# A mixture-of-experts kernel on one Trainium2 core: expert weights in one DMA of 128 rows in place of five

## The chip, the cores and the metric

The kernel runs as one launch on one core of a Trainium2 chip. The metric is the device time of an execution in microseconds. Three executions of the kernel before took 876.63, 877.82 and 879.81 us; the median is 877.82. One more execution was recorded by the hardware profiler, and all rows below are from it.

## The reference

There are 2048 tokens (4 x 512) of width 512. Two gated residual blocks follow each other; `x` is added to what each gives.

```python
def _layernorm(x, axis=-1, eps=1e-05): ...
# block 1: e = min(clip(token id, 0, 24999) // 6250, 3) of each token; ctx is ctx_2048, (4, 512, 512)
n = _layernorm(x)
x = x + tanh(g_xattn[0]) * ((silu(n @ ctx[e].T) * (n @ ctx[e].T)) @ ctx[e].T)
# block 2: 32 experts, the 8 best of each token
n = _layernorm(x)
scores = softmax(n @ wg.T)
weights, idx = top_k(scores, 8);  weights = weights / sum(weights)
for each token t and each of its 8 experts e:
    h = silu(n[t] @ w1[e]) * (n[t] @ v1[e])          # w1, v1: (32, 512, 192)
    out[t] += weight[t, e] * (h @ w2[e])             # w2: (32, 192, 512)
x = x + tanh(g_ffn[0]) * out
```

Everything is float32 at the interface.

## The kernel before

The program has four stages on one core.

*Preparation.* SP loads the four context matrices (1 MB each, L345) and then the weights of experts 0 and 1; TensorE transposes the contexts (L633).

*Block 1.* Tokens are sorted by their expert into 19 tiles of 128. For each tile GpSimd gathers rows of `x` (L398), VectorE takes their statistics (L955), and two matrix products with the context follow. The sum goes to `out` by scatter, and its normalized, split form with the gates to the tensor `table` in HBM.

*Sorting.* The 2048 x 8 pairs of token and expert are sorted into tiles of 128 that belong to one expert each; 148 tiles are run here.

*The expert stage.* For each tile t GpSimd gathers 128 rows of `table` (2176 bytes each, `gather_h`, L462) into one of four buffers, which lie in the space of `xg`. TensorE transposes the tile (`transpose_h`, L770), multiplies it with w1 and v1 side by side (`up`, L661: 12 matmuls, since each operand is kept as a high and a low half), transposes the hidden tile (L791) and multiplies it with w2 (`down`, L801 to L806). ScalarE and VectorE move results out of PSUM in between; ScalarE copies y into `ysb`, which lies in `cstage`, and GpSimd adds its rows to `out` in HBM by an accumulating scatter (`add_rows`, L475). The tiles are software-pipelined: in step t TensorE runs `up` of t, transposes t+2 and runs `down` of t-2. GpSimd issues, in one fixed order, the gather of t+4 and then the scatter of t-3. A scatter waits for the landing of earlier ones wherever two could touch the same row; the first four wait for all before them.

*The weights.* An expert's weights take 2560 floats on each of 128 partitions (`WEXP`): for each of the four blocks of 128 input rows the 192 columns of w1 and the 192 of v1, then rows 0 to 127 of w2, and then its rows 128 to 191, which stand twice, on partitions 0 to 63 and 64 to 127. SP loads them in `weights` into one of two stages `wst`; ScalarE (`split_high`, L562) and VectorE (`split_low`, L1140) split them into bfloat16 halves in `wsp`, which has four slots. The split of expert e+1 runs beside the first tile of expert e. When VectorE is through with a stage, SP loads the next expert but one into it: it waits until the load before has landed (`s_win`) and the stage is split (`s_wlo`). The order of all this is written out by hand; no scheduler moves instructions.

`s_win` counts landed DMAs of weights, 16 for each DMA; L356 to L360 are the five DMAs of a load, and L370 is SP's wait before one.

Of the kernel before, what the change touches and what calls it, by code (L numbers as in the profile page):

```python
# [25 lines left out]
P = 128  # L26
B, S, D = 4, 512, 512
T = B * S
TP = T // P
KD = D // P  # L30
# [5 lines left out]
E, K, F = 32, 8, 192  # L36
# [9 lines left out]
GU = 2 * F  # L46
# [3 lines left out]
F2 = F - P  # L50
# [31 lines left out]

def program(nc, x, itok, ctx4, g_x, g_f, wg, w1, v1, w2, out):
    table = nc.dram_tensor("table", (NR, ROW // 2), U32).ap()
# [3 lines left out]
    with ExitStack() as ctx:  # L88
# [131 lines left out]
        wst = sb("wst", [P, 2, WEXP])  # L220
# [53 lines left out]
        dyn = bass.ds  # L274
# [63 lines left out]
        def _(sp):  # L338
# [14 lines left out]
            def weights(e, stage):  # L353
                st13 = wst[:, stage, 0:KD * GU].rearrange("p (k n) -> p k n", k=KD)
                at = KD * GU
                sp.dma_start(st13[:, :, 0:F], w1[dyn(e, 1)].rearrange("a (k p) f -> p (a k) f", p=P)).then_inc(s_win, 16)  # L356
                sp.dma_start(st13[:, :, F:GU], v1[dyn(e, 1)].rearrange("a (k p) f -> p (a k) f", p=P)).then_inc(s_win, 16)
                sp.dma_start(wst[:, stage, at:at + D], w2[dyn(e, 1), 0:P].rearrange("a f d -> (a f) d")).then_inc(s_win, 16)
                for h in range(2):
                    sp.dma_start(wst[h * F2:(h + 1) * F2, stage, at + D:at + 2 * D],  # L360
                                 w2[dyn(e, 1), P:F].rearrange("a f d -> (a f) d")).then_inc(s_win, 16)

            weights(0, 0)
            sp.wait_ge(s_win, 80)
            weights(1, 1)
            with sp.Fori(1, E // 2) as i:
                for h in range(2):

                    sp.wait_ge(s_win, i * 160 + 80 * h)
                    sp.wait_ge(s_wlo, i * (2 * WPART) + WPART * (h - 1))  # L370
                    weights(i * 2 + h, h)
            sp.wait_ge(s_win, 80 * E)

# [123 lines left out]
        def _(act):  # L497
# [60 lines left out]
            def split_high(e, n):  # L558

                act.wait_ge(s_win, e * 80 + 80)  # L560
                at = slice(n * WP, (n + 1) * WP)
                act.activation(wsp[:, dyn(e % SLOTS, 1), 0, at], wst[:, dyn(e % 2, 1), at], ACT.Copy).then_inc(s_whi, 1)  # L562
# [636 lines left out]

_INS = ["x", "itok_BxS_13_99985", "ctx_2048", "g_xattn", "g_ffn", "L0_ffn_wg", "L0_ffn_w1", "L0_ffn_v1", "L0_ffn_w2"]  # L1200

# [15 lines left out]
```

## Time and profile before

| | |
|---|---|
| median of three executions | 877.82 us (876.63 to 879.81) |
| the profiled execution | 876.29 us, of it 874.5 in the span from first to last instruction |
| TensorE matmuls | 760.9 us busy, 87% of the span |
| VectorE, GpSimd, ScalarE | 601.7, 540.6 and 438.8 us busy |
| DMA queue of SP (q1: loads) | 46400 packets, 46.76 MB, 16.1% of 16 engines over the span |
| DMA queue of GpSimd (q0: gathers and scatters) | 38272 packets, 97.20 MB, 52.2% |

All DMAs, whoever issues them, are carried out by the same 16 DMA engines. The share of a queue is the time that its packets took, over 16 engines and the span or stretch. The preparation fills the first 32 us, block 1 lasts to about 211 us, sorting to about 290, and the expert stage from there to the end.

### The profile page before, as it was taken

The numbers are of one execution on the slowest core, as the hardware profiler recorded it, in microseconds if no ns is written. First come the engines' busy times: TensorE is split into PE (matmuls) and PEld (weight loads), VectorE is DVE, ScalarE is ACT, GpSimd is POOL, SyncE is SP. The second block draws the span as 40 slices with busy tenths as digits, with TensorE's granted clock in tenths as the row PEclk, the third lists the DMA queues.
The fourth block names the chain that finished last, engine by engine and source line by source line (L and its number), as shares of the span: only waits on it lengthen the run. The fifth ranks groups of instructions, "written<-read, shape, count | busy, mean of one in ns | idle before, by whom it ended". The sixth has DMA issues, their size and how long they took to land.

```text
span 874.5 us, 25317 instructions
## 1 busy us (share of the span) xinstructions
PE 760.9 (87%) x5408; PEld 465.6 (53%) x5409; DVE 601.7 (69%) x2068; ACT 438.8 (50%) x1097; POOL 540.6 (62%) x495
## 2 busy tenths in 40 slices
PE   4698889885567788999999999999999999999991
PEld 4454545454223455555665666666666656656660
DVE  8568888887989555676666666667666766776650
ACT  3565465554595344454454544445455544544430
POOL 1567777777000438666766666766767667667762
PEclk9899899897555899999999999999999999999995
DMA  6612222222000768999999989999899899998883
GB/s 202 206 55 96 77 76 85 91 81 88 26 1 5 223 158 192 223 195 256 215 206 227 232 203 212 224 232 214 200 217 257 208 244 223 206 212 186 155 147 49
DMA packets 84708, 144.37 MB, mean 165 GB/s; under 512 B 8864, under 2 KB 41632, under 8 KB 84672
## 3 DMA queue, kind: packets, MB, share of 16 engines
q0 software_dynamic: 38272, 97.20, 52.2%
q1 hardware_dynamic: 46400, 46.76, 16.1%
q8 instruction: 14, 0.23, 0.1%
q14 instruction: 22, 0.18, 0.1%
HBM read 94.32 MB, written 49.61 MB: 165 GB/s over the span
## 4 chain that ended last, share of the span: by engine, by line
PE 49%; issue 5%; DMA 5%; ACT 2%; DVEq 1%; DVE 1%; ACTq 1%; POOLq 0%; POOL 0%
PE bank L661 26%; PE bank L770 6%; DMA out_rows<-cstage,s_i 3%; PE bank L801 3%; PE bank L802 3%; PE bank L806 3%; PE bank L805 3%; PE bank L803 3%; PE bank L791 2%; ACT wsp L562 2%; DMA xg<-table,g_i 1%; DVEq L320 0%; DVE wsp L1140 0%; DVE guT L1163 0%; ACTq L562 0%
## 5 line engine op out<-in xcount | busy, mean ns | idle before, releaser
L475 POOL DMA_INDIRECT out_rows<-cstage,s_i x148 | 240.1, 1622 | 137.1 <-ACT s_i L570 61.3
L661 PE MATMUL bank<-wsp,xT 128*128 x1776 | 314.1, 327 | 6.0 <-issue 5.8
L661 PEld LDWEIGHTS bank<-wsp,xT 128*128 128x128 f16 x1776 | 168.1, 98 | 103.8 <-issue 8.9
L462 POOL DMA_INDIRECT xg<-table,g_i x152 | 151.7, 998 | 115.4 <-DVE g_i L1133 59.5
L1174 DVE SCALAR_TENSOR_TENSOR th<-sil,gw,bank 128x192 f32<-128x192 f32 x148 | 61.0, 412 | 187.9 <-ACT sil L577 180.9
L577 ACT ACTIVATE sil<-bank 128x192 f32<-128x192 f32 x148 | 48.4, 327 | 162.2 <-PE bank L661 160.7
L1147 DVE COPY xT<-bank 128x1024 f16<-128x1024 f16 x150 | 102.4, 683 | 9.4 <-PE bank L770 9.4
L582 ACT ACTIVATE guhl<-th 128x192 bf16<-128x192 f32 x148 | 53.6, 362 | 109.8 <-DVE th L1174 108.6
L569 ACT ACTIVATE cstage<-bank 128x512 f32<-128x512 f32 x148 | 87.1, 589 | 33.9 <-PE bank L806 33.8
L770 PE MATMUL bank<-id_h,xg 128*128 128x128 f16 x1200 | 92.3, 220 | 13.5 <-DMA xg<-table,g_i 13.5
L1140 DVE TENSOR_TENSOR wsp<-wst,wsp (+1 forms) x160 | 99.0, 684 | 0.1
L770 PEld LDWEIGHTS bank<-id_h,xg 128*128 128x128 f16 x1200 | 79.8, 98 | 34.3 <-DMA xg<-table,g_i 9.4
L562 ACT ACTIVATE wsp<-wst (+1 forms) x160 | 92.5, 618 | 1.0
L801 PE MATMUL bank<-wsp,guT 128*128 x148 | 56.5, 381 | 10.1 <-DVE guT L1163 10.1
L661 PE MATMUL bank<-CT,guT 128*128 x228 | 59.9, 419 | 1.7 <-ACT guT L526 1.7
L805 PE MATMUL bank<-wsp,guT 128*128 x148 | 56.4, 381 | 0.0
L802 PE MATMUL bank<-wsp,guT 128*128 x148 | 56.4, 381 | 0.0
L806 PE MATMUL bank<-wsp,guT 128*128 x148 | 56.3, 381 | 0.0
L803 PE MATMUL bank<-wsp,guT 128*128 x148 | 56.3, 381 | 0.0
L791 PEld LDWEIGHTS bank<-id_b,guhl 128*128 128x128 bf16 x444 | 37.2, 98 | 34.7
L1163 DVE COPY guT<-bank 128x384 bf16<-128x384 bf16 x148 | 51.6, 349 | 5.7 <-PE bank L791 5.6
L661 PE MATMUL bank<-CT,xT 128*128 x228 | 52.3, 379 | 3.3 <-ACT xT L534 3.3
(230 smaller groups left out, 1110.8 us busy)
## 6 DMA issues: line engine op xcount, KB each, us to landing
wst<-in_L_ffn_w SPq DMA_DIRECT2D x32, 384.0 KB
wst<-in_L_ffn_v SPq DMA_DIRECT2D x32, 384.0 KB
wst<-in_L_ffn_w SPq DMA_DIRECT2D x32, 256.0 KB
wst<-in_L_ffn_w SPq DMA_DIRECT2D x64, 128.0 KB
cstage<-in_ctx SPq DMA_DIRECT2D x4, 1024.0 KB, 7.1
xg<-table,g_i POOLq DMA_INDIRECT x152, 4.8
out_rows<-cstage,s_i POOLq DMA_INDIRECT x148
xg<-in_x,from_i POOLq DMA_INDIRECT x22, 4.0
```

Source lines behind the costliest of these rows:

```text
L462: pool.indirect_dma_start(hrow_w[:, r], None, table, bass.IndirectOffsetOnAxis(ap=g_i[:, r:r + 1], axis=0))\
L475: pool.indirect_dma_start(out, bass.IndirectOffsetOnAxis(ap=s_i[:, r:r + 1], axis=0), ysb[:, r], None, compute_op=ALU.add).then_inc(s_add[ ...
L562: act.activation(wsp[:, dyn(e % SLOTS, 1), 0, at], wst[:, dyn(e % 2, 1), at], ACT.Copy).then_inc(s_whi, 1)
L569: act.activation(ysb[:, t.mod(4)], py[t.mod(2)][:, :], ACT.Copy).then_inc(s_y, 1)
L661: mm_ = pe.matmul(dst, lhs[:, (part * KD + k) * P:(part * KD + k + 1) * P], weights(w, k), start=first and k == 0 and (part, w) == (0, 0), ...
L770: last = pe.transpose(tp[b][:, c * P:(c + 1) * P], hrow[:, t.mod(4), c * P:(c + 1) * P], id_h[:, :])
L801: pe.matmul(py[b][:, :], a, w2_(P, 0, 0), start=True, stop=False)
L802: pe.matmul(py[b][:, :], a, w2_(P, 1, 0), start=False, stop=False)
L803: pe.matmul(py[b][:, :], lo, w2_(P, 0, 0), start=False, stop=False)
L805: pe.matmul(py[b][:, :], c, w2_(P, 0, 1), start=False, stop=False)
L1140: dve.tensor_tensor(wsp[:, dyn(e % SLOTS, 1), 1, at], wst[:, dyn(e % 2, 1), at], wsp[:, dyn(e % SLOTS, 1), 0, at], ALU.subtract).then_inc( ...
L1147: dve.tensor_copy(hT[:, b], tp[b]).then_inc(s_hte, 1)
```

## The change

The host now puts an expert's weights together as one array of 128 rows of 2560 floats (10 KB), in the layout that the stage `wst` has on its 128 partitions (`laid_out`): w1 and v1 interleaved by block, rows 0 to 127 of w2, and the remaining 64 rows of w2 twice. The kernel takes that array, `wexp`, in place of w1, v1 and w2, and loads an expert with one DMA of 128 rows. A load moves 1.31 MB either way. Rows that were 768 bytes (w1, v1) and 2 KB (w2) in HBM are now 10 KB. The thresholds on `s_win` go from 80 to 16 for each expert. Everything else is unchanged; from `weights` on, lines stand 7 lines higher.

```diff
--- before.py
+++ after.py
@@ -80,7 +80,7 @@
         eng.wait_ge(sem, value)
 
 
-def program(nc, x, itok, ctx4, g_x, g_f, wg, w1, v1, w2, out):
+def program(nc, x, itok, ctx4, g_x, g_f, wg, wexp, out):
     table = nc.dram_tensor("table", (NR, ROW // 2), U32).ap()
     xr = x.rearrange("b s d -> (b s) d")
     tok_in = itok.rearrange("b (q i) -> (b q) i", i=TP)
@@ -351,25 +351,18 @@
                     sp.dma_start(out[T:NR], zero_row[:, 0:D].bitcast(F32)).then_inc(s_zeroed, 16)
 
             def weights(e, stage):
-                st13 = wst[:, stage, 0:KD * GU].rearrange("p (k n) -> p k n", k=KD)
-                at = KD * GU
-                sp.dma_start(st13[:, :, 0:F], w1[dyn(e, 1)].rearrange("a (k p) f -> p (a k) f", p=P)).then_inc(s_win, 16)
-                sp.dma_start(st13[:, :, F:GU], v1[dyn(e, 1)].rearrange("a (k p) f -> p (a k) f", p=P)).then_inc(s_win, 16)
-                sp.dma_start(wst[:, stage, at:at + D], w2[dyn(e, 1), 0:P].rearrange("a f d -> (a f) d")).then_inc(s_win, 16)
-                for h in range(2):
-                    sp.dma_start(wst[h * F2:(h + 1) * F2, stage, at + D:at + 2 * D],
-                                 w2[dyn(e, 1), P:F].rearrange("a f d -> (a f) d")).then_inc(s_win, 16)
+                sp.dma_start(wst[:, stage], wexp[dyn(e, 1)].rearrange("a p n -> (a p) n")).then_inc(s_win, 16)
 
             weights(0, 0)
-            sp.wait_ge(s_win, 80)
+            sp.wait_ge(s_win, 16)
             weights(1, 1)
             with sp.Fori(1, E // 2) as i:
                 for h in range(2):
 
-                    sp.wait_ge(s_win, i * 160 + 80 * h)
+                    sp.wait_ge(s_win, i * 32 + 16 * h)
                     sp.wait_ge(s_wlo, i * (2 * WPART) + WPART * (h - 1))
                     weights(i * 2 + h, h)
-            sp.wait_ge(s_win, 80 * E)
+            sp.wait_ge(s_win, 16 * E)
 
 
         @block.gpsimd
@@ -557,7 +550,7 @@
 
             def split_high(e, n):
 
-                act.wait_ge(s_win, e * 80 + 80)
+                act.wait_ge(s_win, e * 16 + 16)
                 at = slice(n * WP, (n + 1) * WP)
                 act.activation(wsp[:, dyn(e % SLOTS, 1), 0, at], wst[:, dyn(e % 2, 1), at], ACT.Copy).then_inc(s_whi, 1)
 
@@ -1197,7 +1190,15 @@
             hidT_out(end.plus(-1))
 
 
-_INS = ["x", "itok_BxS_13_99985", "ctx_2048", "g_xattn", "g_ffn", "L0_ffn_wg", "L0_ffn_w1", "L0_ffn_v1", "L0_ffn_w2"]
+_INS = ["x", "itok_BxS_13_99985", "ctx_2048", "g_xattn", "g_ffn", "L0_ffn_wg"]
+
+
+def laid_out(w1, v1, w2):
+
+    up = np.concatenate([w1.reshape(E, KD, P, F), v1.reshape(E, KD, P, F)], axis=3)
+    up = up.transpose(0, 2, 1, 3).reshape(E, P, KD * GU)
+    rest = w2[:, P:F]
+    return np.ascontiguousarray(np.concatenate([up, w2[:, 0:P], np.concatenate([rest, rest], axis=1)], axis=2))
 
 
 def kernel(**inputs):
@@ -1210,6 +1211,9 @@
         a = np.ascontiguousarray(inputs[name])
         arrays[f"in_{name}"] = a
         args.append(nc.dram_tensor(f"in_{name}", a.shape, mybir.dt.from_np(a.dtype), kind="ExternalInput").ap())
+    a = laid_out(*(np.asarray(inputs[f"L0_ffn_{n}"]) for n in ("w1", "v1", "w2")))
+    arrays["in_wexp"] = a
+    args.append(nc.dram_tensor("in_wexp", a.shape, mybir.dt.from_np(a.dtype), kind="ExternalInput").ap())
     args.append(nc.dram_tensor("out_rows", (NR, D), F32, kind="ExternalOutput").ap())
     program(nc, *args)
     r = run_bass_kernel_spmd(nc, [arrays], core_ids=[0])
```

On SP, behind the last two context loads, stand the loads of experts 0 and 1. Before (names after `<-` are the arrays in HBM):

```order
L345 DMA cstage<-in_ctx_2048 128x4x512 [waits ctx_transposed] x2
L356 DMA wst<-in_L0_ffn_w1 128x4x192
L357 DMA wst<-in_L0_ffn_v1 128x4x192
L358 DMA wst<-in_L0_ffn_w2 128x512
L360 DMA wst<-in_L0_ffn_w2 64x512 x2
L356 DMA wst<-in_L0_ffn_w1 128x4x192 [waits weights_in]
```

The same place on SP now:

```order
L345 DMA cstage<-in_ctx_2048 128x4x512 [waits ctx_transposed] x2
L354 DMA wst<-in_wexp 128x2560
L354 DMA wst<-in_wexp 128x2560 [waits weights_in]
L359 UNCONDITIONAL_BRANCH
L359 ISA
```

Five DMAs for an expert have become one, directly behind the context as before; the wait for the first load's landing stands ahead of the second, as before. The other place on SP is the body of its loop, which loads all further experts; one half of it is shown. Before (ISA rows are register work and waits):

```order
L370 ISA [waits weights_in]
L356 ISA [waits weights_low]
L356 DMA wst<-in_L0_ffn_w1 128x4x192
L357 DMA wst<-in_L0_ffn_v1 128x4x192
L358 DMA wst<-in_L0_ffn_w2 128x512
L360 ISA
L360 DMA wst<-in_L0_ffn_w2 64x512 x2
L369 REGISTER_ALU
```

The same half of the loop now:

```order
L363 ISA [waits weights_in]
L354 ISA [waits weights_low]
L354 DMA wst<-in_wexp 128x2560
L362 REGISTER_ALU
L354 ISA [waits weights_low,weights_in]
```

The waits are the same two, ahead of one DMA in place of five; the last row already belongs to the other half. On the other four engines no instruction comes, goes or moves; ScalarE's wait in `split_high` has another number.

## Rows read from the trace of the kernel before

**Rows 1.** busy by stretch: us, PE, PEld, DVE, ACT, POOL, clock, DMA share, GB/s

```profile
290.00:365.00 75.00, 66.47 (x496) 40.78 (x497) 46.13 (x167) 32.80 (x88) 41.48 (x32) 0.98 0.80 184
365.00:848.00 483.00, 472.18 (x3604) 294.55 (x3603) 317.13 (x1161) 239.24 (x650) 337.39 (x258) 1.00 0.93 214
```

**Rows 2.** what L770, the transposes of gathered rows, waits for, 365 to 850

```profile
its engine sat idle before it (us, times) until:
who waited for it (us, times):
```

**Rows 3.** gathers of L462, 365 to 850 us

```profile
DMA to landing us min/median/max: 4.1/4.8/7.1
```

**Rows 4.** DMA issues, 800 to 850 us: queue, count, median us to landing

```profile
xg<-table,g_i POOLq DMA_INDIRECT x14, 4.3
```

**Rows 5.** GpSimd's timeline, 459 to 475: start, us, what, [idle before]

```profile
459.92 0.99 POOL L462 DMA_INDIRECT xg<-table,g_i  x1 [0.30 <-issue]
```

**Rows 6.** TensorE's timeline, 459 to 475 us

```profile
469.10 0.61 PE L770 MATMUL bank<-id_h,xg 128*128 128x128 f16 x8
...
472.74 0.61 PE L770 MATMUL bank<-id_h,xg 128*128 128x128 f16 x8
```

**Rows 7.** the page's groups, ScalarE's split: busy, mean ns, idle before

```profile
L562 ACT ACTIVATE wsp<-wst (+1 forms) x160 | 92.5, 618 | 1.0
```

**Rows 8.** SP's timeline, 310 to 350 us

```profile
316.63 0.38 SPq L356 DMA_DIRECT2D wst<-in_L_ffn_w  x1
...
318.50 1.25 SPq L360 DMA_DIRECT2D wst<-in_L_ffn_w  x2
```

**Rows 9.** DMA queues, 459.5 to 474.5 us: packets, MB, share of engines

```profile
q1 hardware_dynamic: 1360, 1.31, 26.0%
```

**Rows 10.** DMA queues, 25 to 26 us

```profile
q1 hardware_dynamic: 459, 0.34, 102.0%
```

**Rows 11.** DMA queues, 21.5 to 22.9 us

```profile
q1 hardware_dynamic: 274, 0.56, 104.3%
```

**Rows 12.** DMA queues and issues, 12.9 to 18.4 us, third context load

```profile
q1 hardware_dynamic: 539, 1.06, 63.7%
...
cstage<-in_ctx SPq DMA_DIRECT2D x1, 1024.0 KB, 5.3
```

**Rows 13.** chain of waits, 285 to 360 us: start, us, what

```profile
308.96 2.92 DMA out_rows<-cstage,s_i
...
314.69 3.32 DMA out_rows<-cstage,s_i
...
321.15 2.87 DMA out_rows<-cstage,s_i
...
328.13 0.18 POOL out_rows L475
...
329.95 4.19 DMA xg<-table,g_i
...
342.94 7.74 DMA xg<-table,g_i
```

**Rows 14.** TensorE's timeline, 318 to 353 us

```profile
324.83 0.62 PE L770 MATMUL bank<-id_h,xg 128*128 128x128 f16 x8 [2.69 <-DMA xg<-table,g_i]
...
334.18 0.62 PE L770 MATMUL bank<-id_h,xg 128*128 128x128 f16 x8 [1.87 <-DMA xg<-table,g_i]
...
350.72 0.62 PE L770 MATMUL bank<-id_h,xg 128*128 128x128 f16 x8 [0.97 <-DMA xg<-table,g_i]
```

**Rows 15.** DMA issues, 316.6 to 330 us

```profile
xg<-table,g_i POOLq DMA_INDIRECT x3, 7.8
```

**Rows 16.** DMA issues, 18.4 to 31 us, fourth context load

```profile
cstage<-in_ctx SPq DMA_DIRECT2D x1, 1024.0 KB, 7.0
```

**Rows 17.** TensorE's timeline, 24 to 34 us

```profile
25.67 3.67 PE L633 MATMUL bank<-id_f,cstage 128*128 128x128 f32 x16 [4.85 <-DMA cstage<-in_ctx]
```

**Rows 18.** VectorE's timeline, 25 to 33 us

```profile
26.61 0.69 DVE L955 BATCH_NORM_STATS2 st<-xg 128x6 f32<-128x512 f32 x1 [2.20 <-DMA xg<-in_x,from_i]
```

## The prediction

> **What bounds the kernel now.** I first cut the span into its stages. From 365 to 848 us, the bulk of the expert stage, TensorE is busy for 472 of 483 us at a granted clock of 1.00; from 290 to 365 us it is busy for 66.5 of 75 us [rows 1]. So there is 11 us of idle TensorE in the long stretch and 8.5 us in the short one, and the reader is to see that all the rest is TensorE's own work, which the change does not touch. The 32 weight loads lie almost wholly beside that work.
>
> Next I looked at what the transposes of gathered rows (L770), the first TensorE work of a tile that needs a DMA, wait for. After 365 us the list under "sat idle before it" is empty: TensorE never waited for a gather there [rows 2]. The gathers themselves do feel the loads: over the same stretch they land 4.1 us after issue at best, 4.8 in the middle and 7.1 at worst [rows 3], while after the last load, from 800 us on, the middle value is 4.3 [rows 4]. How much more they could bear is read from one of the gathers issued beside a load: issued at 459.92 us [rows 5], its tile is transposed at 469.10 [rows 6], 9.18 us later. (The gather is the 48th and so is the block of eight transposes; tiles follow each other at 3.64 us, 469.10 to 472.74, in the same rows.) With 7.1 us at worst, about 2.1 us is left; against the quiet 4.3 a load may hold a gather up by 4.9 us before TensorE notices.
>
> The weights themselves are never late either: ScalarE's split of the staged weights (L562), the only reader that waits for them, has 1.0 us of idle time ahead of all its 160 instructions [rows 7].
>
> **The change part by part.** *SP's issues.* A load is five issues before and one after. Before, the first starts at 316.63 us and the last two, from 318.50, take 1.25 us, so a load occupies SP's queue for 3.1 us [rows 8]; one issue of 0.38 us stays. SP otherwise waits for the stage to come free, and nobody waits for SP's issuing, so 30 x 2.7 us there is worth nothing by itself. The thresholds of the waits change in step with the number of DMAs and add no wait.
>
> *The engines' time of a load.* In a stretch of 15.0 us with exactly one load, its queue took 26.0% of the 16 engines for 1.31 MB [rows 9]: 3.90 us of all engines. The trace has no 10 KB packet, so I bound it. In a stretch with 768 byte packets nearly alone, 0.34 MB took 102.0% of 1.0 us, 3.0 us a MB; in one with 2 KB packets alone, 0.56 MB took 104.3% of 1.4 us, 2.61 us a MB [rows 10, 11]. On one of 16 engines that is 36.9 and 85.5 ns a packet, so about 7.7 ns plus 0.038 ns a byte, and 397 ns for 10 KB; eight rows for each engine make 3.2 us (an estimate from those two rows). Lower end: no fixed part at all, 3.1 us. Upper end: the context load, whose packets are 2 KB and whose slow beginning is included, took 63.7% of 5.5 us for 1.06 MB [rows 12], 3.3 us a MB, or 4.3 us for a load. I take 3.2 us, which follows the nearest rows: 0.7 us less engine time a load, 22 us over all loads. In the long stretch this is hidden behind TensorE and worth 0: a load would have to hold gathers up by more than 4.9 us to cost anything, and making it vanish would gain nothing.
>
> *The first tiles, 290 to 350 us.* Here there is no slack, and this is where I expect the gain. GpSimd issues scatters and gathers in one order, and the first scatters each wait for the landing of the one before, so the chain of waits runs through their landings. Scatters follow at 308.96, 314.69, 321.15 and 328.13 us [rows 13]: 5.73 us apart while no load is under way, then 6.46 and 6.98, with the load issued at 316.63 [rows 8] among their packets. The two together lost 1.98 us. The gather behind the last, at 329.95, lands in an ordinary 4.19 us [rows 13], and TensorE had waited 1.87 us for it at 334.18 [rows 14]. So 1.9 us is the cap for this load. At 324.83 TensorE waits 2.69 us for a gather [rows 14] that landed 7.8 us after issue, the middle one of its stretch [rows 15]; that wait does not add to the cap, since the time won would be waited again at 334.18. The next load makes a gather take 7.74 us [rows 13], 3.4 over the quiet 4.3, for which TensorE waits 0.97 us at 350.72 [rows 14]. Cap 2.9 us in all. The load stays, with 3.2 instead of 3.9 us of work, in one burst in place of pieces over some 3 us of issuing that meet two scatters and two gathers. I take about half of each: 1.0 and 0.5, together -1.5 us. The lower bound of the gain is a loss, in the rival below.
>
> Here a rule speaks on the order of service. The row shows a gather landing 3.5 us late (7.8 against 4.3) behind loads of small packets [rows 4, 15]. The Trainium skill (DMA: Bandwidth & Descriptors, section Queues, rings and completion order) says that an engine takes turns between its queues and changes over only when a whole packet, which may hold many descriptors, is through. If the turn were one row of 10 KB, a gather with four packets on each engine (in the trace they hold two rows each) would wait 4 x 0.4 = 1.6 us, and the first cap would be reached: a sum of -2.4 in place of -1.5. If all eight rows are one turn it waits 3.2 us. A delay of 3.5 us behind packets of 37 ns agrees with turns of many descriptors, so I keep -1.5.
>
> *The start.* The fourth context block lands in 7.0 us where the third took 5.3 [rows 12, 16], with the first weight load issued right behind it, and TensorE waits 4.85 us for it, until 25.67 [rows 17]. At best the change gives back the 1.7 us. Against that, VectorE waits until 26.61 for the gather of the second tile of x [rows 18], 0.9 us after the context. If that gather has to stand behind the whole first load, it lands at 25.67 + 3.2 = 28.9, 2.3 us later, and the attention stage starts filling 2.3 us later. So -1.7 to +2.3; I see no row that favours one side and take 0.
>
> **Sum.** The profiled execution took 876.29 us (its span is 874.5, and 1.8 lies around it). 876.3 - 1.5 = 874.8. The median of the runs shown, 877.82, is 1.5 above the profiled execution; on that footing the forecast is 877.8 - 1.5 = 876.3 us. The runs shown differ by 0.36% among themselves, so 0.3%, 2.6 us, is about what this kernel lets one tell from no change.
>
> **Rivals.** *Faster:* both caps are reached, 2.9 in the first tiles and 1.7 at the start, -4.6 us: 873.2. For it speaks that every microsecond named is a wait for a DMA in the chain; against it, that five sixths of the load's engine time stays. Chance 0.2.
>
> *Slower:* the 10 KB rows hold gathers and scatters longer than the small ones did. Place: the gathers without slack, at 324.83 and 350.72 and the one of the first tiles beside them, and the gather of x at the start. Price: with the upper end of 4.3 us as one block, a gather lands 4.3 + 4.3 = 8.6 us after issue against 7.8, +0.8 three times, 2.4; at the start 25.67 + 4.3 - 26.61 = 3.4. Together +5.8 us: 883.6; with half of it 880.7. It decides from a block of 3.5 us (7.8 - 4.3) on. A block over 4.9 us would reach the long stretch too, with 25 loads in it, and cost ten or more; the rows give no such figure. Chance of this side 0.15.
>
> *The change does not do what it says:* a row of 10 KB is cut into packets of 2 KB or less, and the load costs 1.31 x 2.61 = 3.4 us or more in the old mixture with gathers. Then nothing but SP's issuing has changed: 0 us, 877.8. Chance 0.15. The forecast itself, the long stretch untouched and one or two microseconds won early, has 0.5, with a range of its own of 875 to 877.8.
>
> **How the numbers follow.** The likeliest time is 876.3. To leave out no more than 2 in 10 the range reaches to the faster rival, 873.2, and to half of the slower one, 880.7. Faster by over 0.3% (below 875.2) needs nearly both caps: the faster rival, 0.2, and a sliver of the forecast make 0.21. Slower by over 0.3% (above 880.4) is most of the slower rival: 0.13. The rest, 0.66, is no measurable change.
>
> **What would show it.** Right: in the profile after, the queue that carries the loads has about a tenth of the packets in a stretch with one load and near 21% instead of 26% of the engines over 15 us; transposes at L770's place still never wait after 365 us, tiles still follow at 3.64 us, and gathers land within 9 us; the scatters from the second to the fifth come closer to 5.7 us apart; the expert stage is one or two us shorter, all of it before 365 us. Wrong: waits for gathers in the long stretch; a load of over 3.9 us; a start of the first attention matmul that has moved by over 2 us; a changed pace of tiles, which would mean that something other than DMA responds to the load.

## The result: slower by half a per cent, and the profile after

The changed kernel takes 881.29 us, the median of 20 executions (879.59 to 886.08), against 877.19 for 20 of the kernel before (873.74 to 880.22) beside it on the same chip. The ratio is 1.0054 with a 95% interval of 1.0039 to 1.0069. Submitted again, it gave 1.0049 (1.0030 to 1.0068). So it is slower by some 4 us; the time lies above the predicted range (873.2 to 880.7), and the likeliest case had been no measurable change.

The profiled execution of the changed kernel took 882.63 us, its span 880.9, which is 6.4 more than before. I cut that span again. First the queues, from its page and then in a stretch of 15 us with one load (packets, MB, share of 16 engines):

```profile
q1 hardware_dynamic: 7488, 46.76, 13.4%
```

```profile
q1 hardware_dynamic: 144, 1.31, 21.4%
```

The second line answers to [rows 9]: a tenth of the packets, the same bytes, and 21.4% of 15.0 us, 3.21 us of all engines. Next the two stretches of [rows 1], with the same columns, and of 372 to 850 us what the transposes wait for, which were L770 and are now L763:

```profile
290.00:365.00 75.00, 63.90 (x451) 39.51 (x459) 41.20 (x153) 30.11 (x80) 37.59 (x30) 0.90 0.72 179
365.00:848.00 483.00, 467.51 (x3536) 294.12 (x3599) 319.96 (x1165) 239.38 (x650) 337.04 (x258) 1.00 0.90 214
```

```profile
L763 PE MATMUL bank<-id_h,xg x1017: 219/219/220, 373.1 to 850.0; 128*128 128x128 f16 x170
its engine sat idle before it (us, times) until:
who waited for it (us, times):
```

As in [rows 2] the list of waits is empty, so gathers still never hold TensorE up in the long stretch. The granted clock there is 1.00 as before. The short stretch is where the profile changed: TensorE was busy for 2.6 us less of the same 75 us and began 459 weight loads in place of 497, at a granted clock of 0.90 instead of 0.98 (in part since the stage began 2.5 us later in this profile). The 4.7 us less of busy time in the long stretch are no lost work: there are nearly as many weight loads, 3599 against 3603, and only fewer recorded matmuls, 3536 against 3604, so some records are missing.

TensorE's timeline at the very beginning of the expert stage, first before, then after (start, us, what, idle before and its releaser):

```profile
285.69 1.01 PE L770 MATMUL bank<-id_h,xg 128*128 128x128 f16 x8 [5.93 <-DMA xg<-table,g_i]
288.49 1.03 PE L770 MATMUL bank<-id_h,xg 128*128 128x128 f16 x8 [1.78 <-DMA xg<-table,g_i]
```

```profile
288.19 1.01 PE L763 MATMUL bank<-id_h,xg 128*128 128x128 f16 x8 [5.87 <-DMA xg<-table,g_i]
293.39 1.03 PE L763 MATMUL bank<-id_h,xg 128*128 128x128 f16 x8 [4.19 <-DMA xg<-table,g_i]
```

Here is the first loss. Before, the second gather's tile is transposed 2.80 us after the first; now 5.20 us after it, all of the difference spent waiting for that gather. Who stands in its way is read from GpSimd's and SP's timelines, before and then after:

```profile
283.46 1.46 POOL L462 DMA_INDIRECT xg<-table,g_i  x1 [0.30 <-issue]
284.27 0.40 SPq L356 DMA_DIRECT2D wst<-in_L_ffn_w  x1
...
286.01 1.14 SPq L360 DMA_DIRECT2D wst<-in_L_ffn_w  x2
```

```profile
286.01 1.46 POOL L455 DMA_INDIRECT xg<-table,g_i  x1 [0.30 <-issue]
286.83 0.34 SPq L354 DMA_DIRECT2D wst<-in_wexp  x1
```

In both kernels SP issues the load of expert 2 just 0.8 us after GpSimd began to issue the second gather. Before, that load entered in five pieces over 2.9 us; now it enters whole. From issue to use the gather took 5.03 us (283.46 to 288.49) and takes 7.38 us now (286.01 to 293.39). The wait has a second price, in the granted clock of two stretches of after and, last, one of before:

```profile
288.00:293.00 5.00, 1.01 (x8) 0.78 (x8) 0.93 (x4) 0.00 (x0) 2.61 (x3) 0.50 0.85 342
293.40:300.00 6.60, 5.85 (x29) 3.65 (x30) 1.27 (x5) 0.70 (x2) 0.94 (x1) 0.50 0.33 112
```

```profile
293.30:298.00 4.70, 4.70 (x43) 3.28 (x42) 4.10 (x12) 3.51 (x8) 0.98 (x1) 1.00 0.21 56
```

After the wait TensorE works 6.6 us more at 0.50, the 1.2 GHz level, where the kernel before is at 1.00, the 2.4 GHz level, 4.8 us after its second tile. By the start of the eighth tile's `up` the changed kernel has lost 3.3 us against its own first transposed tile.

The second loss stands in the chain of waits of after (start, us, what), in SP's timeline and in TensorE's:

```profile
343.49 8.88 DMA xg<-table,g_i
```

```profile
343.77 0.33 SPq L354 DMA_DIRECT2D wst<-in_wexp  x1
```

```profile
345.51 0.61 PE L763 MATMUL bank<-id_h,xg 128*128 128x128 f16 x8
346.17 0.38 PE L795 MATMUL bank<-wsp,guT 128*128 x1
...
352.43 1.04 PE L763 MATMUL bank<-id_h,xg 128*128 128x128 f16 x8 [3.06 <-DMA xg<-table,g_i]
353.26 0.63 PE L794 MATMUL bank<-wsp,guT 128*128 x1
```

```profile
352.40:358.00 5.60, 5.57 (x36) 3.42 (x37) 1.61 (x7) 0.84 (x3) 2.21 (x3) 0.72 0.86 206
```

It answers to the last rows of [rows 13] and [rows 14], but at the gather before that one, the 16th of the stage. In the kernel before, the load came just as close behind this gather (GpSimd, SP, TensorE):

```profile
339.63 0.99 POOL L462 DMA_INDIRECT xg<-table,g_i  x1 [0.30 <-DMA out_rows<-cstage,s_i]
339.92 0.38 SPq L356 DMA_DIRECT2D wst<-in_L_ffn_w  x1
345.90 0.62 PE L770 MATMUL bank<-id_h,xg 128*128 128x128 f16 x8 [0.25 <-DMA xg<-table,g_i]
```

There the delay was spread: TensorE waited 0.25 us for this gather and 0.97 for the next, which took 7.74 us. Now the 16th gather, with the load 0.28 us behind it as before, takes 8.88 us, and TensorE waits 3.06 us. The matmuls behind the wait then take 0.63 in place of 0.38 us and the transposes 1.04 in place of 0.61, at a granted clock of 0.72 over the stretch: what runs from 352.43 to 355.62 takes 3.2 us, and the same work from 357.57 to 359.26 takes 1.7, so another 1.5 us are lost. From the `up` ahead of the wait (347.25) to the one behind it (355.62) it is 8.4 us, where the pace is 3.64.

To compare runs I use one table. It gives, from each run's one profiled execution, the time from the first transposed tile of the expert stage to the start of `up` of its 8th, 12th and 21st tile; the last column is from the 21st to the last of 148.

| run | early loads (experts 2 to 5) | first to 8th | 8th to 12th | 12th to 21st | sum | 21st to 148th |
|---|---|---|---|---|---|---|
| before | five pieces | 30.60 | 19.59 | 35.75 | 85.94 | 477.0 |
| changed | one DMA | 33.90 | 17.67 | 38.72 | 90.28 | 476.8 |
| changed, again | one DMA | 34.11 | 19.75 | 38.31 | 92.17 | 477.0 |
| e1 | one DMA, 2 KB rows | 32.24 | 18.36 | 40.94 | 91.54 | 477.6 |
| e2 | one DMA, 5 KB rows | 33.77 | 18.80 | 36.99 | 89.56 | 477.1 |
| e7 | one DMA | 34.12 | 19.70 | 35.91 | 89.73 | 476.8 |
| e13 | one DMA | 33.88 | 22.38 | 38.18 | 94.43 | 476.7 |
| e3 | five pieces | 31.08 | 19.86 | 35.17 | 86.11 | 477.0 |
| e8 | five pieces | 30.74 | 19.98 | 36.08 | 86.79 | 476.8 |
| e12 | five pieces | 30.82 | 21.19 | 34.32 | 86.33 | 476.7 |
| e14 | five pieces | 31.32 | 20.36 | 36.25 | 87.93 | 476.8 |
| e4 | one DMA, expert 2 held | 29.45 | 18.71 | 38.34 | 86.50 | 476.9 |
| e5 | one DMA, three held | 29.43 | 21.78 | 36.16 | 87.36 | 476.8 |
| e6 | five pieces, three held | 30.22 | 20.71 | 33.84 | 84.77 | 476.9 |
| e11 | five pieces, expert 2 held | 30.37 | 19.51 | 36.04 | 85.92 | 476.8 |
| e15 | five pieces, expert 2 held | 30.31 | 23.22 | 36.03 | 89.56 | 477.2 |
| e9 | four DMAs of 32 rows | 32.03 | 24.69 | 40.02 | 96.74 | 500.2 |
| e10 | four DMAs of 32 rows, expert 2 held | 30.37 | 25.62 | 37.34 | 93.33 | 499.9 |

What the reader is to see: the column "first to 8th" parts the kernels without overlap (32.2 to 34.1 with one DMA, 30.6 to 31.3 with five pieces, under 30.4 with the load of expert 2 held back), and the last column is the same for all but e9 and e10. Where no load is held, the sum parts them too: 89.6 to 94.4 with one DMA, 85.9 to 87.9 with five pieces. The middle column parts nothing. The profiled execution of e13 took 888.32 us, the longest of its seven, so its row is high.

### The profile page after: what moved, and what is told of

The parts are those of the page before. It is cut to its first block, busy times and chain, and to the rows that moved or that the text cites. A ratio compares the mean times of both kernels' runs of the same rounds, so it can differ in the third digit from the quotient of the medians.

```text
span 880.9 us, 24946 instructions
## 1 busy us (share of the span) xinstructions
PE 757.6 (86%) x5315; PEld 466.4 (53%) x5409; DVE 602.8 (68%) x2068; ACT 438.5 (50%) x1097; POOL 543.0 (62%) x495
## 4 chain that ended last, share of the span: by engine, by line
PE 51%; issue 5%; DMA 3%; ACT 2%; DVE 1%; DVEq 1%; ACTq 1%; POOL 0%; POOLq 0%
PE bank L654 27%; PE bank L763 6%; PE bank L795 4%; PE bank L799 3%; PE bank L798 3%; PE bank L796 3%; PE bank L784 2%; PE bank L794 2%; ACT wsp L555 2%; DMA xg<-table,g_i 1%; DMA out_rows<-cstage,s_i 1%; DVEq L320 0%; DVE wsp L1133 0%; DVE guT L1156 0%; ACTq L555 0%
## 5 line engine op out<-in xcount | busy, mean ns | idle before, releaser
L763 PE MATMUL bank<-id_h,xg 128*128 128x128 f16 x1200 | 93.2, 221 | 15.7 <-DMA xg<-table,g_i 15.7
L562 ACT ACTIVATE cstage<-bank 128x512 f32<-128x512 f32 x148 | 87.2, 589 | 34.4 <-PE bank L799 34.1
L763 PEld LDWEIGHTS bank<-id_h,xg 128*128 128x128 f16 x1200 | 80.6, 99 | 36.4 <-DMA xg<-table,g_i 11.2
L795 PE MATMUL bank<-wsp,guT 128*128 x148 | 56.3, 381 | 5.4 <-DVE guT L1156 1.0
L798 PE MATMUL bank<-wsp,guT 128*128 x148 | 56.3, 381 | 0.0
L796 PE MATMUL bank<-wsp,guT 128*128 x148 | 56.3, 381 | 0.0
L799 PE MATMUL bank<-wsp,guT 128*128 x148 | 56.3, 381 | 0.0
L597 ACT ACTIVATE CT<-iota_h,m_lo 128x128 f16<-128x128 f16 x152 | 44.6, 389 | 12.9 <-DVE m_lo L1049 11.1
```

Of the source, the lines that this page charges most:

```text
L562: act.activation(ysb[:, t.mod(4)], py[t.mod(2)][:, :], ACT.Copy).then_inc(s_y, 1)
L763: last = pe.transpose(tp[b][:, c * P:(c + 1) * P], hrow[:, t.mod(4), c * P:(c + 1) * P], id_h[:, :])
L795: pe.matmul(py[b][:, :], a, w2_(P, 1, 0), start=False, stop=False)
L796: pe.matmul(py[b][:, :], lo, w2_(P, 0, 0), start=False, stop=False)
L798: pe.matmul(py[b][:, :], c, w2_(P, 0, 1), start=False, stop=False)
L799: pe.matmul(py[b][:, :], c, w2_(P, 1, 1), start=False, stop=True).then_inc(s_md, 1)
```

## The experiments

Three theories stood beside each other. **A**: long rows do it; a gather without slack stands behind packets of 10 KB. **B**: one burst does it; an engine works off all that one DMA hands it before it turns to the gather, whatever the length of the rows. **C**: neither; the order of chance in block 1 and the granted clock moved. The diffs are against the changed kernel, unless the text names the kernel before. Ratios are to the kernel before with the 95% interval, from 10 to 12 executions where nothing else stands. Of the diffs the main lines are shown; changed thresholds on `s_win` and the host's layout are left out.

**Changed, again, e1, e2, e3: row length against number of DMAs.** The first of these four is the changed kernel as it is.

> The changed kernel once more, as the control of this group and for a second profile. Theory A (long packets: where a gather has no slack, it stands behind rows of 10 KB; three such places, the second tile of x, the second gather of the expert stage and the gather at about 344 us, and the idle TensorE there also falls to the lower clock): 1.005 times the kernel before, and in the profile the second gather of the expert stage again lands 6 to 7 us after issue (before 4.7), the second tile of x again about 8 us after issue with the first attention matmuls at about 32 us and 38 us. Theory B (one burst: a load handed over in one DMA holds the engines, whatever the length of its rows): the same here. Theory C (the order of events in block 1 shifts by chance and with it the granted clock; not the DMA): 1.005 in the median, but the 2.5 us by which sorting begins late in the profile of the changed kernel need not come back.

e1 keeps one DMA, and lays the array out so that it has 640 rows of 2 KB; e2 the same with 256 rows of 5 KB (`c=2`). e3 keeps the new array and loads it with five DMAs of 128 rows of 2 KB.

```diff
-                sp.dma_start(wst[:, stage], wexp[dyn(e, 1)].rearrange("a p n -> (a p) n")).then_inc(s_win, 16)
+                sp.dma_start(wst[:, stage].rearrange("p (c n) -> p c n", c=5),
+                             wexp[dyn(e, 1)].rearrange("a c p n -> p (a c) n")).then_inc(s_win, 16)
```

> One DMA for each expert as in the changed kernel, but the host lays the array out as five blocks of 128 rows of 2 KB, so that one DMA reads 640 rows of 2 KB. Only the length of the rows differs from the changed kernel. Theory A: back to the kernel before, 0.997 to 1.001, since eight rows of 10 KB on an engine become forty of 2 KB and a gather gets its turn earlier; the second gather of the expert stage lands within 5 us. Theory B: as slow as the changed kernel, 1.004 to 1.006, with that gather at 6 us or more. Theory C: anywhere between 0.998 and 1.006, without relation to the gathers.

> One DMA for each expert of 256 rows of 5 KB, the middle between the changed kernel and the version with 2 KB rows. Theory A: between the two, about 1.002, with the delay of the second gather of the expert stage between 4.7 and 6.6 us. Theory B: 1.004 to 1.006 as the changed kernel. Theory C: no relation to the length of rows.

```diff
-                sp.dma_start(wst[:, stage], wexp[dyn(e, 1)].rearrange("a p n -> (a p) n")).then_inc(s_win, 16)
+                for c in range(5):
+                    sp.dma_start(wst[:, stage, c * D:(c + 1) * D],
+                                 wexp[dyn(e, 1), :, c * D:(c + 1) * D].rearrange("a p n -> (a p) n")).then_inc(s_win, 16)
```

> The host array of the changed kernel, loaded in five DMAs of 128 rows of 2 KB each. Against the version of one DMA with 2 KB rows only the number of DMAs differs. Theory A: 0.997 to 1.001, like one DMA with 2 KB rows. Theory B: back to the kernel before, 0.998 to 1.001, while one DMA with 2 KB rows stays at 1.005. If both versions with 2 KB rows stay at 1.005, it is neither the length nor the burst but that the load finishes its w1 part later or reads from one array.

Measured: the changed kernel again 1.0049 (1.0030 to 1.0068), e1 1.0030 (1.0013 to 1.0046), e2 1.0031 (1.0015 to 1.0046), e3 0.9996 (0.9978 to 1.0014). The same bytes from the same array cost nothing in five DMAs, so the new layout is neutral and the number of DMAs is what matters. One DMA is slower with rows of 2 KB too, which A alone does not give; but the 1.0030 of e1 and the 1.0031 of e2 also lie below the 1.004 to 1.006 that B gave. Whether 10 KB rows add some of their own (1.005 against 1.003) stays open, since the intervals overlap. TensorE's second tile in e1 and then e3:

```profile
290.18 1.03 PE L764 MATMUL bank<-id_h,xg 128*128 128x128 f16 x8 [3.55 <-DMA xg<-table,g_i]
```

```profile
291.65 1.03 PE L765 MATMUL bank<-id_h,xg 128*128 128x128 f16 x8 [1.49 <-DMA xg<-table,g_i]
```

The wait of 1.78 us before is 1.49 in e3, 3.55 in e1, 4.19 in the changed kernel. The gathers of the long stretch say the same with 25 loads each. From the packet records, the time from issue to last packet of the first gather behind a load averages 6.32 us in the kernel before and 6.13 in e3; with one DMA it is 6.55 in e2, 6.75 in the changed kernel and 7.55 in e1. A load's work is 3.87, 3.74, 3.20, 3.20 and 3.97 us per engine in these five, in that order. So with one DMA the first gather's delay grows with the load's work; with five DMAs of 3.74 us it is held less than with one of 3.20, and the delay is spread over the next gathers (the second: 5.97 us in e3, 4.80 in the changed kernel).

The packet records also show in what order the engines serve the two queues, and it is not B's. At the second gather of the stage, the gather's first row follows the load's first row by 2.40 us in e1, 2.56 in e2 and 2.68 in the changed kernel, when 283 of 640, 151 of 256 and 80 of 128 rows of the load have begun; it is 0.80 us in e3 and 1.46 before. Until then the load is alone, and after that both queues share the engines while the load goes on. In e1 these are the DMA queues from 285.2 to 287.5 us and then from 287.6 to 291.5:

```profile
q1 hardware_dynamic: 264, 0.54, 91.1%
```

```profile
q0 software_dynamic: 231, 0.83, 53.4%
q1 hardware_dynamic: 366, 0.72, 49.8%
```

One engine then takes rows of both in turn. In the changed kernel a row of the gather ends at 290.810 us, two rows of the load end within 2 ns of it, and the three rows that begin there are all of the load. Places at which a row of the load is the only one that can follow a row of GpSimd's on its engine number 224 in the changed kernel, all later than 1.5 us behind a load's first row, in 29 of 30 loads. So an engine does not work off a whole DMA first. A load in one DMA keeps GpSimd's rows out for 2.3 to 2.7 us, whether its own rows are of 2 or of 10 KB (the six profiles with one DMA there), and one in five pieces for 0.8 to 1.5 us (five profiles). What ends that time is not shown. Nor is it shown whether the number of DMAs shortens it or their spacing, since SP issues the five some 0.5 to 0.7 us apart and no run parts the two.

**e4, e5, e6, e7: move the loads.** e4 holds the load of expert 2 until the fourth buffer's first gather has landed; e5 holds those of experts 4 and 5 for later gathers as well; e6 does the same to the kernel before; e7 holds the first load until four attention products of block 1 are done.

```diff
             weights(1, 1)
-            with sp.Fori(1, E // 2) as i:
+            sp.wait_ge(s_win, 32)
+            sp.wait_ge(s_wlo, 5)
+            sp.wait_ge(s_hrow[3], 16)
+            weights(2, 0)
+            sp.wait_ge(s_win, 48)
+            sp.wait_ge(s_wlo, 10)
+            weights(3, 1)
+            with sp.Fori(2, E // 2) as i:
```

> The changed kernel with one more wait: SP issues the load of expert 2 only when the first four gathers of the expert stage have landed, so that no load stands before the second gather. Theory A+B joined (a gather waits behind the first piece of a load, and the cost is paid only in the first tiles of the expert stage): the step from the first to the second transposed tile falls from 5.2 us (before 2.8) to under 3 us, and the time from 1.005 to about 1.002 (-2.5 us). Theory C (block 1 and the clock): no change, 1.005.

In e5 (and e6, with the thresholds of five DMAs) these two lines stand ahead of the loads of experts 4 and 5, which are written out in the same way:

```diff
+            sp.wait_ge(s_hrow[2], 48)
             weights(4, 0)
...
+            sp.wait_ge(s_hrow[3], 64)
             weights(5, 1)
```

> The changed kernel with the loads of experts 2, 4 and 5 each held until the gather that they would delay has landed (the fourth, the eleventh and the sixteenth gather). Theory A+B: besides the 2.5 us of the second gather the stall of 5.7 us between tiles 8 and 9 shrinks by about 2 and the one of 8.4 us between tiles 13 and 14 by about 4 (a part of which moves to the gathers behind): about -6 us, 0.998 to 0.999, faster than the kernel before. Theory C: 1.005.

> The kernel before, five DMAs for each expert, with the same three holds. Theory A+B: there is less to win, as the first gather behind a load waits less: 1 us at the second gather, 2 to 3 us at tiles 8 to 15: -3 us, 0.996 to 0.998. If it comes out where the changed kernel with the holds does, the layout as such is neutral and all of its loss was the gathers without slack. Theory C: 1.000.

```diff
+            sp.wait_ge(s_mm1, 4)
             weights(0, 0)
```

> The changed kernel with the loads of experts 0 and 1 held until four tiles of block 1 have had their first product, so that no load lies beside the gathers of x at the start. Theory A+B as the first profiles show it (block 1 starts 1 to 3 us late but sorting then starts between 0.4 us early and 2.6 us late, without relation to that): the start becomes 1.5 to 3 us earlier, the total moves by less than 1.5 us, 1.003 to 1.005. If the start counts in full: 1.002 or less. Theory C: anything within 1.003 to 1.007.

Measured: e4 1.0015 (0.9990 to 1.0040), e5 1.0031 (1.0008 to 1.0053), e6 0.9981 (0.9956 to 1.0005), e7 1.0041 (1.0019 to 1.0063). Holding one load of 32 back takes the second gather's wait away, in e4:

```profile
290.02 1.03 PE L770 MATMUL bank<-id_h,xg 128*128 128x128 f16 x8 [0.76 <-DMA xg<-table,g_i]
```

From 4.19 to 0.76 us, the column "first to 8th" falls by 4.5 us, and about 3 us of the time come back. e5 missed the 0.998 to 0.999 expected of it, and shows that moving a burst is no cure in itself. SP's, GpSimd's and TensorE's timelines:

```profile
322.96 0.33 SPq L354 DMA_DIRECT2D wst<-in_wexp  x1
```

```profile
324.21 0.99 POOL L470 DMA_INDIRECT xg<-table,g_i  x1 [0.31 <-issue]
```

```profile
331.31 1.00 PE L778 MATMUL bank<-id_h,xg 128*128 128x128 f16 x8 [4.05 <-DMA xg<-table,g_i]
```

The held load of expert 4 is released just ahead of the next gather, whose tile then makes TensorE wait 4.05 us. e7 leaves the loss where it was, though the first load no longer meets the start; that speaks against the start as its place.

**e8 to e11: early loads in pieces, and another way to cut.** e8 loads experts 2 to 5 in five pieces and all others with one DMA (the pieces count on a semaphore of their own, which SP passes on):

```diff
+            def weights_in_five(e, stage):
+                for c in range(5):
+                    sp.dma_start(wst[:, stage, c * D:(c + 1) * D],
+                                 wexp[e:e + 1, :, c * D:(c + 1) * D].rearrange("a p n -> (a p) n")).then_inc(s_early, 16)
+                sp.wait_ge(s_early, 80 * (e - 1))
+                sp.sem_inc(s_win, 16)
```

> The changed kernel, except that the loads of experts 2 to 5, the four that fall into the first tiles of the expert stage, come in five DMAs of 128 rows of 2 KB from the same array; the loads of experts 0 and 1 and of 6 to 31 stay one DMA. If the whole loss is paid at gathers without slack in the first tiles: back to the kernel before, 0.999 to 1.001, though 28 of 32 loads are as in the changed kernel. If the long stretch or the start of block 1 has a part in it: 1.002 or more.

e9 cuts a load by rows, into four DMAs of 32 rows of 10 KB; e10 is e9 with expert 2 held as in e4; e11 is the kernel before with expert 2 held.

```diff
+                for r in range(4):
+                    rows = slice(r * P // 4, (r + 1) * P // 4)
+                    sp.dma_start(wst[rows, stage], wexp[dyn(e, 1), rows].rearrange("a p n -> (a p) n")).then_inc(s_win, 16)
```

> The rows of 10 KB stay, but a load is four DMAs of 32 rows in place of one of 128, two rows for each engine and DMA. Theory B (what holds a gather is the share that one DMA hands to an engine): like the five DMAs of 2 KB rows, 0.999 to 1.001, and the second gather of the expert stage lands within 5 us. Theory A (the length of a row): as slow as the changed kernel, 1.004 to 1.005.

> Four DMAs of 32 rows of 10 KB, and the load of expert 2 held until the fourth gather has landed. If theory B holds, a candidate that beats the kernel before: 0.997 to 0.999, with the second gather 1.7 to 1.8 us after the first (before 2.8). If theory A holds: 1.001 to 1.002, as the changed kernel with that hold.

> The kernel before with nothing but the hold of expert 2's load until the fourth gather has landed. 1.1 us less at the second gather, nothing elsewhere: 0.998 to 0.9995. If it ends at 1.000 or above, the 1.1 us are given back at a later load.

Measured: e8 1.0023 (1.0000 to 1.0047), e11 0.9987 (0.9968 to 1.0007), and, from six executions each, e9 1.0421 (1.0387 to 1.0455) and e10 1.0400 (1.0363 to 1.0437). e8 lies between the two kernels and tells no theory from another by its time; its table row is that of five pieces. e9 and e10 missed what every theory gave. e9's queue of loads over 390 to 850 us, and what its transposes wait for there (busy us, mean ns, idle before and its releaser):

```profile
q1 hardware_dynamic: 4800, 32.77, 29.6%
```

```profile
L765 PE MATMUL bank<-id_h,xg 128*128 128x128 f16 x928 | 70.9, 219 | 18.8 <-DMA xg<-table,g_i 18.6
```

25 loads in 29.6% of 460 us are 5.4 us each. The packets of 10 KB take 720 ns in the middle, against 385 ns in the changed kernel. Now gathers do hold TensorE up in the long stretch, by 18.6 us, and the stretch from the 21st to the last tile grows by 23 us. The worst gather behind a load reaches its last packet 9.55 us after issue, beyond the 9.18 us of slack that [rows 5, 6] give.

**e12 to e15: one place at a time.** These say in which loads the loss lies. e12 is e3 with only experts 0 and 1 loaded by one DMA, e13 is e3 with only experts 2 to 5 so, e14 the reverse of both: experts 0 to 5 in five pieces, 6 to 31 with one DMA. e15 is e14 with expert 2 held as in e4. Of e13:

```diff
+            def weights_in_one(e, stage, n):
+                sp.dma_start(wst[:, stage], wexp[e:e + 1].rearrange("a p n -> (a p) n")).then_inc(s_early, 16)
+                sp.wait_ge(s_early, 16 * n)
+                sp.sem_inc(s_win, 80)
...
+            sp.wait_ge(s_win, 160)
+            sp.wait_ge(s_wlo, 5)
+            weights_in_one(2, 0, 1)
```

> One part of the change alone: the loads of experts 0 and 1 as one DMA of 128 rows of 10 KB, all others as five DMAs of 128 rows of 2 KB from the same array (that version with five throughout measured 0.9996). If the start of block 1 carries through to the end: the second tile of block 1 starts its product at about 40 us (before 37), and the time is 1.002 to 1.003. If it washes out in block 1: 0.999 to 1.001.

> The other part alone: the loads of experts 2 to 5 as one DMA of 10 KB rows, all others as five DMAs of 2 KB rows. If the loss is all paid at gathers without slack in the first tiles: 1.004 to 1.005. If the start has a share of about 0.25%: 1.002 to 1.003. The second gather of the expert stage lands 6 to 7 us after issue in either case.

> The remaining part alone: the loads of experts 0 to 5 as five DMAs of 2 KB rows, those of experts 6 to 31 as one DMA of 10 KB rows. These 26 loads lie in the stretch in which gathers have at least 2 us of slack: 0.999 to 1.001, in the profile no wait of TensorE for a gather after 370 us. A long-stretch cost would show as 1.002 or more.

> As the version with one DMA from expert 6 on, and the load of expert 2 held until the fourth gather has landed: 1.1 us less at the second gather than the kernel before, 0.997 to 0.9995, like five DMAs with that hold (0.9987). If one DMA per load has any worth once it does no harm, it is below that; I expect none, since the long stretch waits for no DMA.

Measured: e12 1.0007 (0.9992 to 1.0022), e13 1.0060 (1.0039 to 1.0081, 7 executions), e14 0.9992 (0.9973 to 1.0011), e15 0.9967 (0.9948 to 0.9986). TensorE's second tile in e13 and in e14:

```profile
294.39 1.03 PE L783 MATMUL bank<-id_h,xg 128*128 128x128 f16 x8 [4.46 <-DMA xg<-table,g_i]
```

```profile
288.12 1.04 PE L783 MATMUL bank<-id_h,xg 128*128 128x128 f16 x8 [1.70 <-DMA xg<-table,g_i]
```

Four loads of 32 as one DMA give the whole loss, with the wait of the changed kernel; the other 28 give nothing that can be measured. That shows the place. e14 and e8 differ in experts 0 and 1 alone, and e12 puts no price on these; the 1.0023 of e8, whose interval reaches 1.0000, is left unexplained.

e15 is faster than both kernels: 875.25 us against 878.38 beside it. Where its gain comes from, its profile cannot tell: that execution took 879.52 us, among its slowest, and though its second tile waits only 0.70 us, it lost 3.6 us between the 8th and the 12th. Whether it owes anything to the one DMA of the later experts is open as well, since e11, which has five pieces throughout and the same held load, overlaps it.

## Why the prediction was wrong, and where it was right

*The long stretch*: right. The list of waits is empty, tiles follow at the old pace (476.8 against 477.0 us from the 21st to the last), and e14 moves nothing. The slack of 4.9 us over a quiet gather held too: 3.2 us of work per load does not reach it, 5.4 us in e9 does.

*The engines' time of a load*: right in size, 3.21 us where 3.2 was forecast, with packets of 385 ns where 397 was worked out. *SP's issues*: worth nothing, as put.

*The start*: taken as 0, and e12 gives 1.0007 (0.9992 to 1.0022) for it. In the profile the rows moved both ways. TensorE's wait for the fourth context block [rows 17] ends at 23.41 instead of 25.67; VectorE's wait of [rows 18] now lasts until 27.13, 0.5 us later, and the second tile of block 1 begins its product at 38.15 instead of 36.95 (the last line is of before):

```profile
27.13 0.69 DVE L948 BATCH_NORM_STATS2 st<-xg 128x6 f32<-128x512 f32 x1 [2.70 <-DMA xg<-in_x,from_i]
```

```profile
38.15 2.76 PE L654 MATMUL bank<-CT,xT 128*128 x12 [1.73 <-ACT xT L527]
```

```profile
36.95 2.76 PE L661 MATMUL bank<-CT,xT 128*128 x12 [1.73 <-ACT xT L534]
```

By the expert stage this shows in no steady way: the first transposed tile comes at 288.19 in the one profile of the changed kernel and at 285.72 in the other, against 285.69 before. Over the profiles here it is 285.6 to 289.7 with one DMA at the start and 282.1 to 289.1 with five pieces there. In the first profile these 2.5 us are a part of the 6.4 by which its span is longer.

*The first tiles*: this step failed. It forecast -1.5 us; the first 21 tiles are 4.3 and 6.2 us longer in the two profiles. Three things went wrong in it.

First, its stretch began at 290 us, and its rows of TensorE at 318. The second gather of the stage, which TensorE already waited for 1.78 us at 288.49, lay just ahead and was never looked at. It is the gather with the least slack of all beside a load, and it lost 2.4 us, with the lower clock 3.3 us by the 8th tile. That loss repeats in each run with one DMA there, as 1.6 to 3.5 us by the 8th tile.

Second, it took for granted that one burst of 3.2 us holds a gather up no more than 3.9 us in pieces do, because a gather behind the pieces had landed after 7.8 us, the middle one of [rows 15]. But the pieces spread their delay over two gathers and more, and the burst lays it on one: from issue to last packet the second gather took 4.67 us before and takes 6.62 now. The Trainium skill (DMA: Bandwidth & Descriptors, section Queues, rings and completion order), from which the prediction drew its rule, says that an engine changes queues only after a whole packet, which may hold many descriptors. The prediction worked out two cases of it, a turn of one row and a turn of all eight. The records show neither by itself: GpSimd's rows are kept out for 2.7 us first, and from then on the turn is one row. In size the second case came close: the second gather's last packet is through 3.06 us later after issue than in e4, where no load is near (6.62 against 3.56). Either delay, 1.6 or 3.2 us, should have been set against each gather in turn; the step kept -1.5 instead.

Third, *the cap of the next load*, 0.97 us at 350.72, was taken as something to win. There the waits of 0.25 and 0.97 us for two gathers became one of 3.06 us for the first of them, and the stretch from the 12th to the 21st tile is 3.0 and 2.6 us longer. The longest wait beside this load is 1.57 to 3.50 us in the seven profiles in which it is one DMA and is not held, and at most 1.56 in the seven with five pieces. The column is less steady: e7, with the same loads, is only 0.2 us longer there. Its load came 1.47 us behind the gather, not 0.28, and its wait was 1.57 us. How closely the load follows the gather may decide; that was not tried by itself.

What the step said of the scatters did happen in one execution. They now follow at 309.09, 314.80, 320.28, 326.14 and 331.95, 5.5 to 5.9 us apart where 6.46 and 6.91 us lay between them before (GpSimd began the last of these at 328.06; the 328.13 of [rows 13], from which the prediction has 6.98, is a later piece of it). Two of them on GpSimd's timeline:

```profile
314.80 1.58 POOL L468 DMA_INDIRECT out_rows<-cstage,s_i  x1 [2.78 <-DMA out_rows<-cstage,s_i]
320.28 1.62 POOL L468 DMA_INDIRECT out_rows<-cstage,s_i  x1 [2.60 <-issue]
```

From the 8th to the 12th tile this profile is 1.9 us shorter than before, which is the whole first cap. The second profile of the changed kernel shows 0.2 longer, with one step of 7.28 us between scatters, and e13 2.8 longer, so that gain is one of chance, not of the change.

*The slower rival* had the right place, gathers without slack behind the load, and the right kind of mechanism, with a chance of 0.15. Its price of 5.8 us came from a block of 4.3 us and from 3.4 us at the start; its condition, a block of 3.5 us or more, was wrong, since a load of 3.2 us of work sufficed. Long rows, which it named as the cause, are not needed (e1, e2). That half of it, 880.7, lies close to the measured time is luck: its 2.4 us for the first tiles measured 4.3 and 6.2, and its 3.4 us at the start nothing that e12 can tell. None of the prediction's four signs of being wrong came: none of them looks at the waits of the first tiles. *The change does not do what it says*: excluded by the 144 packets of a load.

So the loss is shown to lie in the loads of experts 2 to 5 (e13, e14) and mostly in the one that meets the second gather (e4); that one DMA, not its layout, causes it (e3). That GpSimd's rows are kept out for 2.3 to 2.7 us behind one DMA, and for 0.8 to 1.5 us behind five, is seen in the packet records; why it is so stays open.

## What to carry to other kernels

Fewer and larger DMAs are free only where what shares the engines has slack; before joining loads, list the transfers that someone already waits for, from the first of the stage on, and set the whole load's engine time against each one's slack. A microsecond saved per load is worth nothing beside a bound engine, and a burst beside one gather without slack costs more than the wait: here 2.4 us of it had become 3.3 by the eighth tile, as TensorE ran on at the lower clock. Join the loads where the trace shows slack, leave the few early ones in pieces, or hold them until the gather is in.

## What the hardware showed that was not expected

A load cut into four DMAs of 32 rows took 5.4 us of engine time instead of 3.2, its 10 KB packets 720 instead of 385 ns, a factor of 1.87. The Trainium skill (SBUF — State Buffer, section Door 1: The DMA port swizzle) says that how fast a DMA goes depends on how many of 16 ports its partitions reach, and 32 consecutive partitions reach half of them; the factor agrees with that, though no run here tried other groups of partitions.

A packet's time was close to a fixed part and a part by bytes in the plain case: 36 ns for 768 bytes, 84 for 2 KB, 385 for 10 KB.

One profile is not one kernel: with the same program the stretch from the 8th to the 12th tile took 17.67 us in one execution and 19.75 in another. Only a stretch that parts whole groups of runs was used as evidence.
